# Pass 0 of a four-stage graph network: a one-hot in PSUM, and edge codes compared in two halves on row strips

**Profiler page.** How to read it: one execution, slowest core, us unless ns; L and a number is a source line. 1 busy time by engine, 2 the same in 40 slices (tenths; PEclk the granted TensorE clock), 3 DMA queues, 4 the chain that set the end, 5 groups by cost and what they waited for, 6 DMA issues and landing times.

```text
span 8996.4 us, 199974 instructions
## 1 busy us (share of the span) xinstructions
PE 8134.4 (90%) x68089; PEld 5930.4 (66%) x68089; DVE 6362.2 (71%) x13539; ACT 3685.1 (41%) x10806; POOL 5262.0 (58%) x4703
## 2 busy tenths in 40 slices
PE   1499999999996799999679999989999998999998
PEld 1256666666642687789557777767777776777776
DVE  2388889999964222222155555559999998999998
ACT  5345444444432001100035555545555554555554
POOL 0488878878874000000057777727777776777775
PEclk9999999999985699999679999989999998999998
DMA  8733343333313997789943333322222222222221
GB/s 296 265 91 101 101 120 104 103 105 105 104 42 123 367 317 274 274 305 342 375 111 83 83 83 83 83 58 53 53 54 54 53 52 45 54 53 53 54 53 37
DMA packets 894188, 1162.35 MB, mean 129 GB/s; under 512 B 238584, under 2 KB 782746, under 8 KB 893230
## 3 DMA queue, kind: packets, MB, share of 16 engines
q1 hardware_dynamic: 699724, 1078.21, 36.8%
q0 software_dynamic: 150336, 28.94, 4.4%
q10 hardware_dynamic: 43426, 45.70, 1.6%
HBM read 1018.20 MB, written 133.22 MB: 128 GB/s over the span
## 4 chain that ended last, share of the span: by engine, by line
PE 55%; DVE 21%; POOL 9%; issue 5%; SPq 4%; DMA 4%; ACT 1%; DVEq 0%; ACTq 0%
PE ps L952 18%; PE ps L1022 10%; POOL arena L778 9%; PE ps L832 8%; DVE msg L2186 6%; PE ps L821 4%; PE ps L910 4%; DMA arena<-adj 3%; DVE arena L2179 3%; DVE dinv L2179 3%; SPq L692 3%; PE ps L917 2%; DVE dinv L1621 2%; DVE invdeg L1621 2%; PE ps L1039 1%
## 5 line engine op out<-in xcount | busy, mean ns | idle before, releaser
L778 POOL DMA_INDIRECT arena<-tab,x_all x3030 | 3247.4, 1072 | 2864.7 <-DMA tab<-stage 1920.4
L796 POOL DMA_INDIRECT adj<-acc x1616 | 1960.9, 1213 | 557.5 <-issue 470.2
L1229 ACT ACTIVATE wide<-ps,not_all 128x256 bf16<-128x256 f32 x1616 | 741.0, 484 | 1193.5 <-PE ps L917 1193.5
L832 PE MATMUL ps<-dinv,acc 128*128 128x384 bf16 x5454 | 991.2, 339 | 46.5 <-DVE acc L1653 46.0
L1415 ACT ACTIVATE arena<-w_iota,rel 128x128 f32<-128x128 f32 x3232 | 988.8, 388 | 13.1
L832 PE MATMUL ps<-invdeg,acc 128*128 128x384 bf16 x5454 | 987.4, 338 | 2.8 <-issue 2.8
L832 PEld LDWEIGHTS ps<-dinv,acc 128*128 128x128 bf16 x5454 | 544.3, 104 | 443.1 <-issue 149.5
L832 PEld LDWEIGHTS ps<-invdeg,acc 128*128 128x128 bf16 x5454 | 543.1, 104 | 395.3 <-issue 100.1
L1792 DVE TENSOR_TENSOR arena<-hot_a,threes 128x1024 bf16<-128x1024 bf16 x606 | 737.2, 1216 | 0.0
L1421 ACT ACTIVATE acc<-arena,unit 128x1024 f32<-128x1024 f32 x303 | 348.2, 1149 | 933.5 <-PE ps L821 931.4
L1421 ACT ACTIVATE arena<-arena,unit 128x1024 f32<-128x1024 f32 x303 | 348.2, 1149 | 930.0 <-PE ps L821 927.9
(11 more groups left out here) (359 smaller groups left out, 13755.2 us busy)
## 6 DMA issues: line engine op xcount, KB each, us to landing
arena<-adj SPq DMA_DIRECT2D x588, 896.0 KB, 5.7
x_all<-src_parts SPq DMA_DIRECT2D x606, 192.0 KB
arena<-rels SPq DMA_DIRECT2D x202, 512.0 KB
arena<-tab SPq DMA_DIRECT2D x1616, 64.0 KB
adj<-zero SPq DMA_DIRECT2D x28, 3136.0 KB, 27.5
arena<-rT SPq DMA_DIRECT2D x404, 128.0 KB
arena<-tab,x_all POOLq DMA_INDIRECT x3030
adj<-acc POOLq DMA_INDIRECT x1616
```

The costliest lines, as they stand in the source:

```text
L778: pool.indirect_dma_start(G[b][:, u, :], None, TABLE[PHASES[p]], bass.IndirectOffsetOnAxis(ap=idx[:, t:t + 1], axis=0)).then_inc(gathered[ ...
L796: pool.indirect_dma_start(adj_cells, bass.IndirectOffsetOnAxis(ap=pair[:, t, 0:1], axis=0), pair16[:, t, 2:3], None).then_inc(celled[g], 16)
L832: mm(picked_rows, x8[:, b, i, :], hot8[j % 2][:, b, :], start=b == i == 0, stop=False)
L1229: act_fn(junk[u % 2], equal_to(u), ACT.Relu, bias=not_all[:, :], accum_out=equals[h][:, u:u + 1]).then_inc(scl[0].sem, 1)
```

**Old kernel.**

| what | value |
|---|---|
| time before | 8995.37 us, median of 3 runs (8994.71 to 8996.33) |
| the profiled execution | 8998.4 us, its span 8996.4 us |
| busy over the span | PE 8134.4 us (90%), VectorE 6362.2 (71%), ScalarE 3685.1 (41%), GpSimd 5262.0 (58%) |
| chain of waits, largest shares | PE L952 18%, PE L1022 10%, GpSimd L778 9%, PE L832 8% |
| pass 0's scatter matmuls on the chain | from 384 us on; the last at 2587.97 us for 8.12 us |
| node stage N0 | its last step ends at 2844.74 us |
| first block transfer of pass 1 | from 2845.86 us |

**Task.**

```python
x_j = node_features[col]
m = jnp.einsum('ei,ej,ijh->eh', x_j, edge_attr_e3nn, W_msg_tp) * norm_msg_tp
m = jax.nn.silu(m)
m = m @ W_msg_lin * norm_lin
agg = jax.ops.segment_sum(m, row, num_segments=n_nodes)
...
def gcn_conv(x, src, dst, W, b, n):      # the second layer, six times
    agg = jax.ops.segment_sum(h[src] * norm[:, None], dst, num_segments=n)
```

**Modification.** It moves the one-hot of the source's low three bits (`hot_a`, an operand of L1792) from SBUF in bf16 to PSUM in fp32. The codes lie on four strips of 32 partitions, two tiles per strip, in four transfers for each batch instead of one. The compare is cut in two halves of four matmuls: the early one (strips 0 and 1) where it stood, the late one (strips 2 and 3) in the middle of the scatter; the fourth strip's products share a PSUM bank with the first's, so each half waits for counts of the other. ScalarE's late counts of a batch follow its own activation and casts, and are followed by the early counts of the next batch; before, all eight of the next batch were counted ahead of its activation. VectorE's copy of the counts goes behind the last placing product.

```diff
--- before.py
+++ after.py
@@ -159,7 +159,7 @@
                   .rearrange("p (k u a f) -> p k u a f", k=3, u=HT, a=A8) for h in range(2)]
         nodes0 = [arena[:, (5 + h) * HE:(6 + h) * HE].rearrange("p (u n) -> p u n", u=HT) for h in range(2)]
         hotT = [arena[:, (7 + h) * HE:(8 + h) * HE] for h in range(2)]
-        codes = [arena[0:BITS, 9 * HE + h * (HE // 2):9 * HE + (h + 1) * (HE // 2)].bitcast(bf16) for h in range(2)]
+        codes = [arena[:, 9 * HE + h * P:9 * HE + (h + 1) * P].bitcast(bf16) for h in range(2)]
         far2 = arena[:, 7 * HE:8 * HE].rearrange("p (u n) -> p u n", u=HT)
         prev = [arena[:, (2 + h) * HE:(3 + h) * HE].bitcast(i32) for h in range(2)]
         nodes = [arena[:, (4 + h) * HE:(5 + h) * HE].rearrange("p (u n) -> p u n", u=HT) for h in range(2)]
@@ -211,7 +211,6 @@
         first = invdeg[:, 3 * T + NB8 // 2:3 * T + NB8 // 2 + P]
         tile_no, src_all, cell_q, src_low = [dinv[:, i * T:(i + 1) * T].bitcast(i32) for i in range(4)]
         dst_rows = dinv[:, 0:NH * P].bitcast(i32)
-        hot_a = sb("hot_a", [P, HT, A8], bf16)
         equals = [sb(f"equals{h}", [P, HT]) for h in range(2)]
         threes = [sb(f"threes{h}", [P, HT, 3, 16], bf16) for h in range(2)]
         rest = sc[0]
@@ -282,6 +281,7 @@
         ps = ctx.enter_context(nc.psum_tensor("ps", [P, 8, CH], fp32))
 
 
+        hot_a = ps[:, 7, 0:HT * A8].rearrange("p (u a) -> p u a", a=A8)
         carried = ps[:, 5, 0:P]
         picked_rows = ps[:, 3, 0:GC]
         turned_rows = ps[:, 2, 0:GT * 16]
@@ -314,7 +314,7 @@
 
         EDGE_PASSES = (0, 7, 8, 9)
         VPER = {0: 18, 7: 6, 8: 6, 9: 6}
-        TPER = {0: 2 + HT, 7: 4, 8: 2, 9: 2}
+        TPER = {0: 3 + HT, 7: 4, 8: 2, 9: 2}
         APER = {0: 3 + HT, 7: 3, 8: 2, 9: 2}
         LOADS = [0, 0, 0, 0, 0, 0, 0, 2 + STRIPS, 1, 1]
         loaded_before = [8 * NB * sum(LOADS[:p]) for p in range(NPASS)]
@@ -541,7 +541,7 @@
         ZEROS_LATE = 4
         def equal_to(u):
 
-            return ps[:, 4 + u // 2, u % 2 * R * P:(u % 2 + 1) * R * P]
+            return ps[:, (4, 5, 6, 4)[u // R], u % R * R * P:(u % R + 1) * R * P]
 
         def cells_done(eng):
 
@@ -574,9 +574,11 @@
 
         HOT = 1
         HOTT, PROD, PRED, HOTA = range(1, 5)
-        REST, LOW, COUNTED, PLACED = 9, 13, 17, 18
-        EXPAND, CODED, SCAT0 = 1, 2, 3
-        SILU, HIGH, MID, EQ0 = range(1, 5)
+        REST, LOW, PLACED, COUNTED = 9, 13, 17, 18
+        EXPAND, CODED, LATE = 1, 2, 3 + HT // 2
+        SCATTERED = 3 + HT
+        SILU, HIGH, MID = 1, 2, 3
+        LATE_EQ, EARLY_EQ = 0, HT
         D_ENDS, D_DEGREES, D_NORMS = 3, 8, 12
         X_ENDS, X_ROOT, X_NORMS = 5, 10, 18
 
@@ -704,10 +706,12 @@
                         sp.load(window_start, base[0:1, ds(k * HT + HT, HT)])
                         for u, start in enumerate([sp.snap(x, min_val=0, max_val=N) for x in window_start]):
                             sp.dma_start(nodes0[h][:, u, :], tab128[ds(start, P), :]).then_inc(nodes_in[h], 16)
-                        sp.wait_ge(ten[0].sem, ten[0].at(k - 3, CODED))
+                        sp.wait_ge(ten[0].sem, ten[0].at(k - 3, LATE))
                         sp.wait_ge(vec[0].sem, vec[0].at(k - 2, PROD))
                         sp.dma_start(col[h][:, :], a["ea8"][:, ds(k * HT * 8, HT * 8)]).then_inc(edges_in[h], 16)
-                        sp.dma_start(codes[h], bits[:, ds(k * HE, HE)]).then_inc(codes_in[h], 16)
+                        for g in range(HT // R):
+                            sp.dma_start(codes[h][32 * g:32 * g + BITS, :], bits[:, ds(k * HE + g * R * P, R * P)]
+                                         ).then_inc(codes_in[h], 16)
 
             def load_sources():
 
@@ -911,10 +915,11 @@
                               nodes0[h][:, u, :], start=True, stop=True)
                 last.then_inc(ten[0].sem, 1)
 
-            def compare(k, h):
-                for u in range(HT):
-                    g = u // R * R * P
-                    last = mm(equal_to(u), codes[h][:, u * P:(u + 1) * P], codes[h][:, g:g + R * P], start=True, stop=True)
+            def compare(k, h, early):
+                for i in range(R):
+                    for g in (0, 1) if early else (2, 3):
+                        both = codes[h][32 * g:32 * g + BITS, :]
+                        last = mm(equal_to(g * R + i), both[:, i * P:(i + 1) * P], both, start=True, stop=True)
                 last.then_inc(ten[0].sem, 1)
 
             halves = [ps[:, half, 0:NB8 // 2] for half in range(2)]
@@ -924,10 +929,14 @@
             pe.wait_ge(vec[0].sem, vec[0].at(-1, HOTT))
             pe.wait_ge(nodes_in[0], 16 * HT)
             expand(0, 0)
-            pe.wait_ge(codes_in[0], 16)
-            compare(0, 0)
+            pe.wait_ge(codes_in[0], 16 * HT // R)
+            compare(0, 0, True)
             pe.wait_ge(ten[0].sem, ten[0].at(-1, CODED))
-            pe.sem_inc(ten[0].sem, TPER[0] - 2)
+            pe.sem_inc(ten[0].sem, HT // 2)
+            pe.wait_ge(scl[0].sem, scl[0].at(-1, EARLY_EQ + R - 1))
+            compare(0, 0, False)
+            pe.wait_ge(ten[0].sem, ten[0].at(-1, LATE))
+            pe.sem_inc(ten[0].sem, HT // 2)
 
             def messages(it, b, last_batch):
                 k, h = it * SL + b, b % 2
@@ -940,13 +949,21 @@
                     pe.wait_ge(nodes_in[1 - h], nth(it, b + 1, 16 * HT))
                     pe.sem_inc(pe_go, 1)
                     expand(k + 1, 1 - h)
-                    pe.wait_ge(codes_in[1 - h], nth(it, b + 1, 16))
-                    pe.wait_ge(scl[0].sem, scl[0].at(k - 1, EQ0 + HT - 1))
+                    pe.wait_ge(codes_in[1 - h], nth(it, b + 1, 16 * HT // R))
+                    pe.wait_ge(scl[0].sem, scl[0].at(k, LATE_EQ + HT - 1))
                     pe.sem_inc(pe_go, 1)
-                    compare(k + 1, 1 - h)
+                    compare(k + 1, 1 - h, True)
                 pe.wait_ge(vec[0].sem, vec[0].at(k, PLACED))
                 pe.sem_inc(pe_go, 1)
                 for u in range(HT):
+                    if u == HT // 2:
+                        if last_batch:
+                            pe.wait_ge(ten[0].sem, ten[0].at(k, LATE - 1))
+                            pe.sem_inc(ten[0].sem, 1)
+                        else:
+                            pe.wait_ge(scl[0].sem, scl[0].at(k, EARLY_EQ + R - 1))
+                            pe.sem_inc(pe_go, 1)
+                            compare(k + 1, 1 - h, False)
                     for half in range(2):
                         for i in range(3):
                             last = mm(halves[half], placed[h][:, i, u, :, :].rearrange("p a f -> p (a f)"),
@@ -1220,17 +1237,18 @@
             tile_signs(BITS // 2 + 2 * NC, NH)
             act.wait_ge(w_in, 16 * LOADED)
             act.wait_ge(ready, SETUP)
-            act.sem_inc(scl[0].sem, SL * APER[0] - HT)
+            act.sem_inc(scl[0].sem, SL * APER[0] - HT // 2)
             act.sem_inc(positions_in, 1)
 
-            def count_equals(k, h):
-                for u in range(HT):
-                    act.wait_ge(scl[0].sem, scl[0].at(k - 1, EQ0 + u - 2))
+            def count_equals(k, h, early):
+                base = scl[0].at(k - 1, EARLY_EQ) if early else scl[0].at(k, LATE_EQ)
+                act.wait_ge(ten[0].sem, ten[0].at(k - 1, CODED if early else LATE))
+                for u in range(HT // 2) if early else range(HT // 2, HT):
+                    act.wait_ge(scl[0].sem, base + u - 2)
                     act_fn(junk[u % 2], equal_to(u), ACT.Relu, bias=not_all[:, :],
                            accum_out=equals[h][:, u:u + 1]).then_inc(scl[0].sem, 1)
 
-            act.wait_ge(ten[0].sem, ten[0].at(-1, CODED))
-            count_equals(0, 0)
+            count_equals(0, 0, True)
 
             def messages(it, b, last_batch=False):
                 k, h = it * SL + b, b % 2
@@ -1242,9 +1260,9 @@
                 act_fn(threes[h][:, :, 0, :], msg[h][:, :, :], ACT.Copy).then_inc(scl[0].sem, 1)
                 act.wait_ge(vec[0].sem, vec[0].at(k, REST))
                 act_fn(threes[h][:, :, 1, :], rest[:, :, :], ACT.Copy).then_inc(scl[0].sem, 1)
+                count_equals(k, h, False)
                 if not last_batch:
-                    act.wait_ge(ten[0].sem, ten[0].at(k, CODED))
-                    count_equals(k + 1, 1 - h)
+                    count_equals(k + 1, 1 - h, True)
 
             def batches(lo, hi, extra=None):
                 with act.Fori(lo, hi) as it:
@@ -1819,7 +1837,7 @@
                 dve.wait_ge(v.sem, v.at(k - 1, PLACED))
                 tt(hot_a[:, :, :], w["iota"][:, 0:A8].unsqueeze(1).to_broadcast([P, HT, A8]),
                    src_a[:, ds(k * HT, HT)].unsqueeze(2).to_broadcast([P, HT, A8]), ALU.is_equal).then_inc(v.sem, 1)
-                dve.wait_ge(ten[0].sem, ten[0].at(k - 2, SCAT0 + HT - 1))
+                dve.wait_ge(ten[0].sem, ten[0].at(k - 2, SCATTERED))
                 for u in range(4):
                     hot_source(k, h, u)
```

(4 more changed lines are left out.)

**Predicted.** The prediction took TensorE to bound pass 0's steady batches and the ScalarE chain its early ones. Gains of 62 us from the compare and 24 us from early batches sum to 86 us: 8909 us, range 8868 to 8955.

**Effect.** Change in run time: -0.68%.

The changed kernel takes 8935.66 us (median of 8 runs, 8924.85 to 8941.5), against 8995.63 us for the kernel before beside it. The ratio is 0.9932, with a 95% interval of 0.9921 to 0.9943: 60 us less, inside the range of the forecast, 27 us above its point.

A forecast was written before the change was run, and what follows sets the result against it.

The forecast's parts named there:

- the compare on row strips: Pass 0, steady batch: TensorE binds; strips run side by side, four matmuls in 0.39 us against eight in 1.04.
- the cost of cutting the compare in two: Pass 0 compare: each half 0.33 us with shape changes, 0.66 for 1.04; gain 0.3 us a batch, 62 us.
- The early batches: Pass 0's 56 early batches: counts moved behind ScalarE's activation remove VectorE's wait, 0.43 us each, 24 us.
- GpSimd as the gate: Pass 0 writes: about 1.3 us apart, GpSimd keeps up; if not, 16 us come through, about 9020 us; slower 0.04.

**Why the prediction was right, and where its sum was too high.**

The forecast was 8909 us (8868 to 8955), 86 us less than before; the kernel takes 8935.66 us, 60 us less. The direction, the main mechanism and the range held.

**The main cause is the compare on row strips.** The step said that TensorE bounds the steady batch and that products on different strips run side by side. Both held. Eight compare products in a row had held TensorE for 0.97 us; on strips they hold it for two times 0.32 us, and the steady batch went from 10.82 to 10.60 us. With the codes put back on one strip, and all else of the change kept, the kernel took 9014.1 us, 78 us more than with strips and 17 us more than the kernel before beside it (8997.5). So the strips are worth more than the whole gain, and the rest of the change costs some of it back. The Trainium skill says, in "TensorEngine Tiling (Array Packing)", Key Properties, that different tiles of the array can run weight loads and matmuls in parallel; the trace agrees: eight products on four strips held TensorE for 0.33 us, and four on one strip for 0.54 us.

**The term that was mis-sized is the cost of cutting the compare in two.** Each half was put at 0.33 us "with its changes of shape", two of them in place of the eight products' 1.04 us (the length of their row; from its start to the scatter's are 0.97), for a gain of 0.3 us a batch, 62 us in all. A half does hold TensorE for 0.32 us, but ahead of it stands a stop of 0.10 us that the sum left out: in all kernels the first 22-row product starts 0.10 us later than the pace of the matmuls before it asks for, behind the fp32 expansion (0.21 us after its last matmul, where these start 0.11 apart) as behind the scatter (0.26 for 0.17). The kernel before paid that stop once a batch, the changed one pays it twice. With it a half costs 0.42 us, and only 0.12 of these are the products: 0.10 is the entry and 0.20 the way back to the scatter. Two halves at 0.42 us take the place of one piece at 1.07 (0.97 and its entry), so the sum comes to 0.23 us; measured are 0.22 us a batch, 44 us over 202 batches. A wait added in the scatter, already met, left the batch at 10.60 us, so the stop isn't the semaphore's. The late half issued twice made the batch 0.43 us longer, 0.32 for the half and 0.10 for the entry. The same section of the Trainium skill says that a change of tiling mode drains TensorE. The stop fits that: it stands at both entries into 22-row products, on one strip as on two, and the scatter's last matmul hands over to the expansion, 128 rows both, at the usual 0.17 us.

**The early batches** were forecast to give 0.43 us each over 56 batches, 24 us, as the counts move behind ScalarE's activation. The early batch fell from 11.24 to 10.68 us, 0.56 us, of which 0.22 is the steady gain: 0.34 us, 19 us in all. VectorE's 0.92 us wait for ScalarE is gone. Three runs narrow down what did it. In the kernel with strips but the old order the early batches stayed at 250 / 1649 x 72 = 10.92 us while its steady ones took 10.18 us, so the strips alone don't do it. With the codes on one strip and the rest of the change kept, the early batch was 250 / 1626 x 72 = 11.07 us, close to its steady 11.03; with the one-hot back in SBUF it was 10.67 us, as in the change. What is left is the cut in halves together with the new order of the counts; no run moved the order alone. The two terms, 44 and 19 us, make 63 of the 65.6 us by which the scatter ends earlier.

**GpSimd as the gate** was the right thing to watch, and its own size was wrong. The forecast said that if GpSimd kept its pace, pass 1 would start near 2829 us and only 16 us would come through. With the one-hot back in SBUF the writes were slow again (1.52 us apart in the steady stretch, against 1.32 with the one-hot in PSUM, where GpSimd keeps up with the batches), yet they ended at 2789 us, pass 1 started 13 us later than with the whole change, and the kernel took 8939.8 us, not to be told from it. The step took the pace of the kernel before for the changed one. Up to the end of the scatter a write came every 1.55 us before and every 1.52 us in that run, and by an estimate from the counts this makes some 38 of the 41 us by which the writes ended earlier. That VectorE's hindrance also ends earlier, with the scatter, counts for less: with the strips alone the pace stayed at 1.55 us, the scatter ended 109 us earlier than before, and the writes only 15 us. Why the pace rose stays open. The PSUM one-hot is worth 13 us by the start of pass 1, and 4 us by the medians, give or take almost 20: not the 50 us that its test was expected to show.

**What the cut in halves gives away.** With the strips alone, in one piece, the steady batch was 10.18 us and the scatter ended 44 us earlier than with the change. That kernel still took 8960.3 us, since its writes ended at 2814 us and pass 1 waited for them; with half of the writes left out it took 8889.5 us, and pass 1 started at 2733 us. So the faster the batches of pass 0 get, the more the pace of the writes decides. The change gives up 0.42 us a batch, and with the one-hot in PSUM has GpSimd done in time; the strips alone had the shorter batch and lost it there.

**What stays open.** About 5 of the 60 us went between the first and the last strip product of passes 8 and 9, which the change doesn't touch. The runs of the changed kernel spread over 17 us, so I don't take it for an effect.

**What to carry to other kernels.**

In a kernel like this one, small-contraction products belong on different row strips, and in one block: eight on four strips took as long as four on two, and each block costs 0.30 us of entry and way back, with four products in it as with eight. A price for "a change of shape" has to count the entry as well as the exit, from the start of the last matmul ahead to the start of the first one behind. Before crediting a speed-up of the bounding engine, follow every other engine's work to the point where the next stage waits for it, and work out that engine's end under the new schedule from a number of instructions and a pace in each stretch: a pace that was 2% quicker over 1419 writes moved the end by some 38 us (an estimate). A part of a change that relieves a second engine can be tested only beside the part that makes that engine the gate.

**What the runs showed of the hardware.**

- GpSimd's indirect writes were slowed by a VectorE product with two SBUF inputs (1.37 to 1.70 us) and hardly by the same product with one input in PSUM (0.96 to 1.17 us), while VectorE's product took 1.22 and 1.21 us. The Trainium skill, in "SBUF — State Buffer", Who interferes with whom, says that an instruction with two SBUF inputs contends with GpSimd's reads, and infers that descriptor generation for a DMA isn't stalled by it; the first part fits, the inference doesn't fit these rows.
- A semaphore wait that is already met, in the middle of a stream of matmuls, cost nothing: 10.60 us a batch with and without it.
- The entry from matmuls of 128 rows into 22-row products stopped TensorE for 0.10 us, from bf16 (0.26 us from start to start for 0.17) and from fp32 (0.21 for 0.11), on one strip as on two. From the last 22-row product to the first scatter matmul it was 0.20 us, on one, two or four strips.
